# Cross attention unrolled and begun in the last attention slot, expert weight splits moved to ScalarE and VectorE

**Profile.** How to read it: one execution, slowest core, us unless ns; L and a number is a source line. 1 busy time by engine, 2 the same in 40 slices (tenths; PEclk the granted TensorE clock), 3 DMA queues, 4 the chain that set the end, 5 groups by cost and what they waited for, 6 DMA issues and landing times.

```text
span 774.3 us, 25728 instructions
## 1 busy us (share of the span) xinstructions
PE 651.9 (84%) x9669; PEld 555.8 (72%) x9669; DVE 550.9 (71%) x1663; ACT 444.8 (57%) x1664; POOL 423.2 (55%) x385
## 2 busy tenths in 40 slices
PE   1677899999999999999987789937893999699980
PEld 1366788888888888888876567625682899599750
DVE  5969789889889889888744379996843666378322
ACT  3258878778778778778767356516531344244420
POOL 2644868668667667667642411050277760464374
PEclk9979999999999999999999989968968899899995
DMA  8960000000000000000002500000011453355332
GB/s 267 267 202 3 5 3 3 4 3 3 4 3 3 4 3 3 4 3 3 4 2 72 148 1 1 0 1 1 15 52 61 136 162 108 87 156 137 109 80 61
DMA packets 58611, 42.25 MB, mean 55 GB/s; under 512 B 5882, under 2 KB 53762, under 8 KB 58500
## 3 DMA queue, kind: packets, MB, share of 16 engines
q1 hardware_dynamic: 53952, 31.17, 14.0%
q0 software_dynamic: 4096, 8.40, 3.7%
q10 hardware_dynamic: 452, 1.13, 0.4%
HBM read 22.59 MB, written 18.09 MB: 53 GB/s over the span
## 4 chain that ended last, share of the span: by engine, by line
PE 60%; DVE 13%; POOL 10%; issue 9%; ACT 4%; DMA 3%; DVEq 0%; POOLq 0%; ACTq 0%; SPq 0%
PE banks L1262 8%; PE banks L1305 6%; PE banks L1576 5%; PE banks L1219 4%; PE banks L1277 4%; POOL x_rows L486 4%; PE banks L1320 4%; POOL arena_c L503 4%; PE banks L1221 3%; PE banks L1220 3%; PE banks L1285 3%; PE banks L1560 3%; PE banks L1571 2%; PE banks L1328 2%; PE banks L1246 2%
## 5 line engine op out<-in xcount | busy, mean ns | idle before, releaser
L559 ACT ACTIVATE arena_b<-banks,negmax 128x128 f32<-128x128 f32 (+1 forms) x512 | 168.7, 369 | 4.9 <-DVE negmax L870 4.9
L420 POOL TENSOR_TENSOR arena_a<-arena_a 128x1024 f32<-128x1024 f32 x64 | 152.9, 2391 | 29.7 <-DVE arena_a L854 29.7
L426 POOL TENSOR_TENSOR arena_b<-arena_b,rsums 128x384 f32<-128x384 f32 x128 | 103.5, 831 | 94.8 <-DVE rsums L880 94.8
L854 DVE TENSOR_TENSOR arena_a<-banks,tabs 128x1024 f32<-128x1024 f32 x128 | 150.2, 1214 | 1.4 <-PE banks L1221 1.0
L559 ACT ACTIVATION_READ_ACCUMULATOR arena_b<-banks,negmax 128x1 f32 x512 | 121.2, 237 | 0.0
L569 ACT ACTIVATE arena_b<-banks 128x384 f32<-128x384 f32 x128 | 56.8, 500 | 74.1 <-PE banks L1305 73.9
L503 POOL DMA_INDIRECT arena_c<-y_rows,dest x64 | 60.7, 949 | 68.4 <-DMA y_rows<-arena_a 42.1
L486 POOL DMA_INDIRECT x_rows<-arena_c,dest x64 | 62.4, 975 | 56.9 <-DVE dest L1102 37.6
L715 ACT ACTIVATE arena_a<-banks 128x256 f32<-128x256 f32 x90 | 34.5, 384 | 86.1 <-PE banks L1576 67.1
L1262 PE MATMUL banks<-wo_sb,arena_c 128*128 128x128 f32 x512 | 65.8, 283 | 5.6 <-ACT arena_c L577 2.1
L1262 PEld LDWEIGHTS banks<-wo_sb,arena_c 128*128 128x128 f32 x512 | 60.7, 195 | 10.8 <-issue 8.5
(11 more groups left out here) (211 smaller groups left out, 1608.9 us busy)
## 6 DMA issues: line engine op xcount, KB each, us to landing
x_rows<-zeros SPq DMA_DIRECT2D x2, 2880.0 KB, 17.1
arena_a<-x_rows SPq DMA_DIRECT2D x30, 192.0 KB
y_rows<-arena_a SPq DMA_DIRECT2D x30, 192.0 KB, 2.2
xs<-in_x SPq DMA_DIRECT2D x4, 512.0 KB, 11.9
arena_b<-in_w SPq DMA_DIRECT2D x1, 2048.0 KB, 8.3
out_x<-xs SPq DMA_DIRECT2D x8, 256.0 KB, 2.6
x_rows<-arena_c,dest POOLq DMA_INDIRECT x64, 2.2
arena_c<-y_rows,dest POOLq DMA_INDIRECT x64, 2.5
```

What stands on the lines that cost most here:

```text
L420: nc.gpsimd.tensor_tensor(qkT[:, s % 2, a], parts[:, m % 2, 0], parts[:, m % 2, 1], ALU.add).then_inc(rope_done, 1)
L426: nc.gpsimd.tensor_tensor(blocks, blocks, rsums[:, t % 2, a].unsqueeze(2).broadcast_to([P, BLOCKS, HT]), ALU.mult)\
L559: last = nc.scalar.activation(probs[:, t % 2, a, stretch(n)], bank(S_BANK + a)[:, stretch(n)], ACT.Exp, bias=negmax[:, a, n:n + 1], accum_ ...
L854: nc.vector.tensor_tensor(parts[:, m % 2].rearrange("p u h (n t) -> p (u h) n t", t=2 * T)[:, two], raw.unsqueeze(1).broadcast_to([P, 2, G ...
```

**Old kernel.**

- time, median of 3 runs: 778.24 us (774.06 to 781.33)
- profiled execution: time, span: 776.14 us, 774.3 us
- TensorE matmul busy: 651.9 us (84%)
- VectorE busy: 550.9 us (71%)
- ScalarE busy: 444.8 us (57%)
- GpSimd busy: 423.2 us (55%)
- chain of waits, by engine: PE 60%, DVE 13%, POOL 10%, issue 9%, ACT 4%, DMA 3%

**Reference program.**

```python
x = x + attn(layernorm(x))                  # 16 heads of 64, rotary, causal
# cross attention by autocorrelation, 16 heads of 8
Q, K, V = heads(layernorm(x) @ wq), heads(ctx @ wk), heads(ctx @ wv)
corr = irfft(rfft(Q) * conj(rfft(K)))       # along the 128 tokens
top_vals, top_idx = top_k(corr, 4)
w = softmax(top_vals)
out = sum(w[i] * roll(V, top_idx[i]) for i in range(4))   # rolled along the 8 features of a head
x = x + out @ wo
# mixture of experts: 14 routed, top 2, and 2 shared
xf = layernorm(x)
gates = softmax(xf @ router_w); top 2, normalised
x = x + sum(gate[e] * ffn_e(xf)) + ffn_shared0(xf) + ffn_shared1(xf)
# ffn: silu(rmsnorm(xf) * rw @ W1) @ W2, hidden 256
```

**Modification.**

- The loop over groups is unrolled on every engine; the copies of the context on GpSimd are gone.
- The transforms and the projections of group 0 are issued in the last attention slot, and layer norm 2 of the first 24 sequences is made during attention. The last head projections use two banks in turn and stand behind the transpose of group 0's spectrum.
- ScalarE copies both hats at once. GpSimd makes the two cross products of the spectrum, their difference, and the spread of the mixing rows; VectorE keeps the rest.
- GpSimd scales the weights in four parts, in steps 2 to 5. The high part of the split is made by ScalarE, the low part by VectorE, both behind the early shared groups.
- The moments take fewer dependent steps. Both halves' tokens are turned ahead of the first half's ranking, and five shared groups instead of four stand ahead of the tiles.

```diff
-EARLY = HALF_GROUPS
+EARLY = HALF_GROUPS + 1
+CROSS = GROUPS + 3
+LN2_AT = STEPS - 4
+LN2_FIRST = B - 2 * G
...
 # GpSimd
-            for_groups(pool, copies)
-            w1_flat = w1_sb.rearrange("p n f -> p (n f)")[:, 0:W1_COLS]
-            pool.wait_ge(w1_ready, 2)
-            nc.gpsimd.tensor_copy(w1_hi, w1_flat).then_inc(w1_split, 1)
-            pool.wait_ge(w1_split, 1)
-            nc.gpsimd.tensor_tensor(w1_lo, w1_flat, w1_hi.bitcast(F32), ALU.subtract).then_inc(w1_split, 1)
+            def cross_spec(g):
+                pool.wait_ge(hats_ready, g + 1)
+                nc.gpsimd.tensor_tensor(cross_a[:], q3[:, :, im], k3[:, :, re], ALU.mult).then_inc(spec_crossed, 1)
+                nc.gpsimd.tensor_tensor(cross_b[:], q3[:, :, re], k3[:, :, im], ALU.mult).then_inc(spec_crossed, 1)
+                pool.wait_ge(spec_crossed, 2 * (g + 1))
+                pool.wait_ge(spec_step, 2 * (g + 1))
+                nc.gpsimd.tensor_tensor(s3[:, :, im], cross_a[:], cross_b[:], ALU.subtract).then_inc(spec_ready, 1)
+            def spread_mix(g):
+                pool.wait_ge(mix_rows, g + 1)
+                if g >= 1:
+                    pool.wait_ge(mix_turned, g)
+                nc.gpsimd.tensor_tensor(
+                    mix[:], mix_row[:].unsqueeze(3).broadcast_to([P, G, DH, H]),
+                    same_head[:].rearrange("p (d h) -> p d h", h=H).unsqueeze(1).broadcast_to([P, G, DH, H]), ALU.mult)\
+                    .then_inc(mix_ready, 1)
+            W1_PARTS = 4
+            for s in range(CROSS):
+                if s < GROUPS:
+                    cross_spec(s)
+                if 0 <= s - 1 < GROUPS:
+                    spread_mix(s - 1)
+                if 2 <= s < 2 + W1_PARTS:
+                    if s == 2:
+                        pool.wait_ge(e_loaded, 16 * 4)
+                    scale_w1(s - 2)
...
 # ScalarE, in the attention slots and behind the router
+                if t == STEPS:
+                    copy_freq(0)
...
+                if t == STEPS:
+                    copy_hats(0)
+                if t == STEPS - 1:
+                    normalise4(0)
...
             copy_turned(0)
+            deviations(1)
+            scale_odd(1)
             exp_logits(0)
-            shared_silu(0)
-            deviations(1)
-            shared_silu(1)
-            scale_odd(1)
             copy_turned(1)
             exp_logits(1)
-            shared_silu(2)
-            shared_silu(3)
+            for g in range(EARLY):
+                shared_silu(g)
+            w1_flat = w1_sb.rearrange("p n f -> p (n f)")[:, 0:W1_COLS]
+            act.wait_ge(w1_ready, 4)
+            nc.scalar.activation(w1_hi, w1_flat, ACT.Copy).then_inc(w1_split, 1)
...
 # VectorE
+            half_moments(1)
+            scales3(1)
+            scale_even(1)
+            shift_logits(0)
             choose(0)
-            half_moments(1)
+            shift_logits(1)
+            plan(0)
+            choose(1)
             add_shared(0, 4)
-            plan(0)
-            scale_tokens(1)
             add_shared(1, 5)
-            choose(1)
-            add_shared(2, 4)
             plan(1)
-            add_shared(3, 5)
+            for g in range(2, EARLY):
+                add_shared(g, 4 + g % 2)
+            dve.wait_ge(w1_split, 1)
+            nc.vector.tensor_tensor(w1_lo, w1_sb.rearrange("p n f -> p (n f)")[:, 0:W1_COLS], w1_hi.bitcast(F32), ALU.subtract)\
+                .then_inc(w1_split, 1)
...
 # TensorE
+                if t == STEPS:
+                    pe.wait_ge(x_consts, 16 * 8)
+                    pe.wait_ge(ctx_loaded, 16)
+                    transform(0)
...
+                if t == STEPS:
+                    project_hats(0)
...
-            for b in range(B - G, B):
-                project_heads(b)
-            for_groups(pe, correlate)
+            turn_spec(0)
+            project_heads(B - G)
+            project_heads(B - G + 1)
+            transform(1)
+            project_heads(B - G + 2)
+            project_heads(B - G + 3)
+            project_hats(1)
+            correlate(0)
+            for s in range(2, CROSS):
...
             turn_tokens(0)
-            pe.wait_ge(w1_ready, 2)
-            pe.wait_ge(residual2, GROUPS)
-            shared(0, 4)
-            rank(0)
-            pe.wait_ge(logits_shifted, 1)
-            shared(1, 5)
-            turn_tokens(1)
-            pe.wait_ge(shared_added, 1)
-            shared(2, 4)
-            rank(1)
-            pe.wait_ge(shared_added, 2)
-            shared(3, 5)
+            turn_tokens(1)
+            rank(0)
+            pe.wait_ge(w1_ready, 4)
+            shared(0, 4)
+            pe.wait_ge(dest_ready, 1)
+            shared(1, 5)
+            rank(1)
+            for g in range(2, EARLY):
+                pe.wait_ge(shared_added, g - 1)
+                shared(g, 4 + g % 2)
```

More of the change, by code:

```diff
@@ L77, with tokens @@
 HALF_GROUPS = HALF // G
-EARLY = HALF_GROUPS
+EARLY = HALF_GROUPS + 1
+CROSS = GROUPS + 3
+LN2_AT = STEPS - 4
+LN2_FIRST = B - 2 * G
 FIRST_B = TURNS
 CHUNKS = HALF // G
[L83 to L112, removed]
+def tokens(g):
+    return slice(g * G * E, (g + 1) * G * E)
 class Tile:
@@ L202, in decoder_layer @@
         corr_sb = arena_a[:, 0:9 * GT]
-        ctx_a, ctx_b, xn4, khat, spec, specT, ctx_o, val_o, mixT = (corr_sb[:, n * GT:(n + 1) * GT] for n in range(9))
+        hats = corr_sb[:, 0:2 * GT]
+        qhat, khat = hats[:, 0:GT], hats[:, GT:2 * GT]
+        xn4, spec, specT, ctx_o, val_o, mixT = (corr_sb[:, n * GT:(n + 1) * GT] for n in range(2, 8))
         freq = arena_a[:, 9 * GT:11 * GT].rearrange("p (a t) -> p a t", a=2)
@@ L371, in _ @@
                 sp.wait_ge(scattered[half], 16 * TOP_K * HALF)
+                if half == 0:
+                    sp.wait_ge(residual2, GROUPS)
                 for r in range(RING):
@@ L448, in _ @@
                 slot(t)
[L451 to L458, removed]
-                        pool.wait_ge(e_loaded, 16 * 4)
[L461 to L468, removed]
@@ L470, in _ @@
[L470 to L477 removed]
+            re, im = slice(1, DK), slice(DK + 1, 2 * DK)
+            q3, k3, s3 = (w.rearrange("p (g f) -> p g f", g=G) for w in (qhat, khat, spec))
@@ L578, in copy_heads, with deviations2, normalise4, copy_freq @@
                                          bank(EVEN + r).rearrange("p (c m f) -> p c m f", c=2, m=2), ACT.Copy).then_inc(heads_ready, 1)
+            def deviations2(n, b):
+                act.wait_ge(var2_ready, n)
+                nc.scalar.activation(tmp_v[:, b], tmp_v[:, b], ACT.Sqrt).then_inc(std2_ready, 1)
+            def normalise4(g):
+                act.wait_ge(shift_ready, 1 if g * G < LN2_FIRST else 2)
+                if g >= 1:
+                    act.wait_ge(freq_made, g)
+                for n in range(g * G, (g + 1) * G):
+                    nc.scalar.activation(xn4[:, n % G * E:(n % G + 1) * E], xs[:, n * E:(n + 1) * E], ACT.Identity,
+                                         bias=shift[:, n:n + 1], scale=rstd[:, n:n + 1]).then_inc(xn4_ready, 1)
+            def copy_freq(g):
+                act.wait_ge(freq_made, g + 1)
+                if g >= 1:
+                    act.wait_ge(hats_made, g)
+                nc.scalar.activation(freq[:].rearrange("p a t -> p (a t)"), bank(0, 2), ACT.Copy).then_inc(freq_ready, 1)
+            def copy_hats(g):
+                act.wait_ge(hats_made, g + 1)
+                if g >= 1:
+                    act.wait_ge(spec_ready, g)
+                    act.wait_ge(spec_step, 2 * g)
+                nc.scalar.activation(hats, bank(2, 2), ACT.Copy).then_inc(hats_ready, 1)
             def slot(t):
@@ L619, in _ @@
                 slot(t)
[L621 to L660, removed]
@@ L695, in shared_silu @@
                         nc.scalar.activation(hT[:, m, c, :], bank(2 * m + c), ACT.Silu).then_inc(hidden_ready, 1)
-            for_groups(act, correlate, {GROUPS: lambda: deviations(0), GROUPS + 1: lambda: scale_odd(0)})
+            for s in range(1, CROSS - 1):
+                if 0 <= s - 1 < GROUPS:
+                    act.wait_ge(spec_turned, s)
+                    nc.scalar.activation(specT[:], bank(4), ACT.Copy).then_inc(specT_ready, 1)
+                if s < GROUPS:
+                    copy_freq(s)
+                if 0 <= s - 2 < GROUPS:
+                    act.wait_ge(ctx_o_made, s - 1)
+                    nc.scalar.activation(ctx_o[:], bank(6), ACT.Copy).then_inc(ctx_o_ready, 1)
+                if s + 1 < GROUPS:
+                    normalise4(s + 1)
+                if s < GROUPS:
+                    copy_hats(s)
+                if s == GROUPS + 1:
+                    scale_odd(0)
+                if 0 <= s - 2 < GROUPS:
+                    act.wait_ge(val_o_made, s - 1)
+                    nc.scalar.activation(val_o[:], bank(7), ACT.Copy).then_inc(val_o_ready, 1)
+                if 0 <= s - 2 < GROUPS:
+                    act.wait_ge(mix_turned, s - 1)
```

(217 more changed lines are left out.)

247 lines of the change are left out of this document (69 added, 178 removed).

**Effect.** The edit hardly moved the run time (-0.37%).

| | time, median | against the kernel before |
|---|---|---|
| kernel before | 775.60 us (773.03 to 781.33, 20 runs) | |
| changed kernel | 772.52 us (770.33 to 779.27, 20 runs) | ratio 0.9963, 95% interval 0.9947 to 0.9979 |

A forecast was written before the change was run, and what follows sets the result against it. The kernel was taken as a serial chain: cross attention, router plan, GpSimd's scatters, expert tiles, gathers. Early start, steady groups, splits, held steps and late split summed as 778.2 - 12 - 2 - 11 + 4 + 1 = 758 us, range 750 to 767.

The forecast's parts named there:

- Removal of the splits from GpSimd: End of cross attention: with GpSimd's split subtraction gone, TensorE's idle time in front of the values shrinks, counted as 11 us.
- The wait: TensorE's idle 12.90 us in front of the values at the end of cross attention; 11 us counted as gain.
- The early start: Start of cross attention: group 0's transforms and hats go inside the last attention slot, gaining about 12 us.
- about 12 us are left as gain: Some 20 us between last attention products and group 0's transpose, with head projections of about 8 us now behind it.
- The steady groups: Cross attention, 8.51 us a group: VectorE gives steps to GpSimd, TensorE's work stays; 0.3 us a group, 2 us in all.
- steps held by GpSimd: Cross attention: GpSimd's short steps and four weight scalings can hold VectorE's steps on SBUF; a loss of 4 us.
- The router's order: Router: both halves' tokens turned ahead of the first plan; its sum comes out about even, so no term.
- The split ahead of the tiles: Before the expert tiles: fifth shared group and split, about 15 us, must fit before the scatters land; 0 to 4 lost, 1 taken.
- What the plan gains passes to the end almost whole: From router plan through GpSimd's 64 scatters, expert tiles and gathers: an earlier plan shortens the kernel by almost as much.
- TensorE stood idle: Ahead of the expert tiles, until the last first-half scatter lands at 597.9: TensorE idled about 11 us of that time.
- the terms named for a slower kernel: GpSimd holds VectorE 2.5 us in eight groups, split delays tiles 7 us, router path 6 us longer: 782 us; slower 0.03.

**Why the prediction was wrong.**

The main cause of the measured outcome: with the split of the expert weights off GpSimd, cross attention ended 9.9 us earlier, and two other parts of the same change gave most of that back. Half 1's router work, put ahead of half 0's ranking, made the stretch from the last sum of cross attention to the first scatter plan 4.8 us longer than before. The split's subtraction, now on VectorE, held one of the scatters, and the scatters took 2.8 us longer. 2.4 us reached the first expert tile. The whole change took 772.5 us, against 775.6 us of the kernel before. With the splits alone moved the kernel took 771.9 us, with the whole change but the old order of the router 766.1 us, and with the whole change but the subtraction in 14 pieces 769.9 us; the kernel before took 776.4 us beside these three. The two last gains do not simply add up: with the old order the held scatter is one of half 1, for which the first tiles do not wait.

- **Removal of the splits from GpSimd, forecast at 11 us: right in the mechanism, 9 to 10 us in size.** The last sum of cross attention begins 9.9 us earlier in the whole change; with the splits alone moved it begins 10.7 us earlier, of which 1.3 us were there before the edit could act. The wait was VectorE's mix, the spreading of the mixing rows, which took 7.77 us instead of 0.69 us while GpSimd's subtraction ran. The Trainium skill, "SBUF — State Buffer", section "Who interferes with whom", says that VectorE and GpSimd share a pair of SBUF ports under an exclusive lock, and that a VectorE instruction with two SBUF inputs contends with a GpSimd instruction that reads SBUF. The trace agrees: the mix began 0.5 us behind the subtraction and ended 0.5 us behind its end.
- **The early start, forecast at 12 us: wrong, and the largest miss.** With the start put back behind attention the kernel took 772.3 us, against 772.5 us. The step that failed is "about 12 us are left as gain". It took the distance between the last attention products and the first transpose as waiting that could be cut, and did not ask what the moved work would push. The last attention products came 8.9 us later. 0.8 us of it was there ahead of the moved work, 2.7 us came in the slot in which ScalarE now made layer norm 2's square root, with two table loads of 1.28 us each, and 5.2 us in the last slot, with the transforms, the hats and their copies in it. The transpose of group 0 still came 9.9 us earlier, but the head projections, 9.1 us of TensorE's time, then stood behind it. At the transpose of group 1 the two kernels were even (448.6 and 448.8 us).
- **The steady groups, forecast 2 us faster, and 4 us taken off for steps held by GpSimd: together about right, by two misses that cancel.** From group 2's transpose to group 7's the changed kernel took 46.0 us, against 44.1 us before, so the steady groups became 1.9 us slower, as the two terms together say. The slowest one, 11.0 us where the others take about 8.9 us, has GpSimd's first scaling of the weights in it, which held a short VectorE step for 1.8 us. But group 2 came 3.0 us sooner behind group 1 than before (8.9 and 12.0 us), which no term had; why was not tried.
- **The router's order, "its sum comes out about even": wrong.** It was put at nothing without a sum. From the last sum to the first plan it took 27.2 us, against 22.4 us before, and 20.0 us when the order alone was put back. In the changed kernel half 0's logits were ready at 527.7 us, but VectorE had half 1's moments and scaling ahead of them, and ScalarE half 1's square root and scaling, and then a table load of 1.28 us: the exponential came 4.6 us later. The ranking then stood 2.6 us behind half 1's tokens on TensorE, whose granted clock had fallen to 0.50 while it waited for them. The 2.4 us between 22.4 and 20.0 us are not of the order: 0.7 us is the shorter chain of moments between choice and plan (2.4 and 1.7 us), and 1.7 us lie ahead of the logits; neither was tried by itself.
- **The split ahead of the tiles, forecast at 1 us for coming late: another mechanism, and about 3 us.** It did not come late in the changed kernel, where it ended at 588.3 us and the last scatter began at 593.3 us. VectorE's subtraction, on two operands in SBUF, held one of the scatters on the critical path: 4.18 us instead of 0.97 us. Cut into 14 pieces it held none, the time from the plan to the first tile fell from 49.0 to 46.1 us, and the kernel took 769.9 us instead of 772.5 us. That VectorE and GpSimd hold each other had been in the profile before, from the other side. With the router's old order, and so an earlier plan, the split does seem to come late, by about 4 us.
- **What the plan gains passes to the end almost whole: right behind the first tile, wrong ahead of it.** The plan came 5.2 us earlier, the first tile 2.4 us and the end 3.1 us. With the router's order put back it was 12.4, 8.6 and 7.7 us, with the splits alone moved 10.2, 4.7 and 5.0 us. Only the variant with the subtraction in pieces passed it on whole from the plan to the tile (3.3 and 3.4 us).

Two smaller readings were off. TensorE stood idle for 12.3 us ahead of the first tile in the kernel before, and for 9.7 us up to the landing of the last scatter, not 11 us. And the terms named for a slower kernel, 20, 7 and 6 us with the 4 and the 1 us taken out, add up to 786 us and not to 782 us. The forecast also started 2.6 us above the kernel before's median of 20 runs; its gain of 20 us stands against 3.1 us measured.

**What to carry to other kernels.**

Work moved ahead into a pipelined stage is not free: look where the stage's own last step lands, here 8.9 us later, and not only at the hole that was closed behind it. When two halves are worked one after the other and the first half's result starts a long serial queue (here 64 scatters), look on every engine at what of the second half stands ahead of that result, and follow the result's chain step by step. A long GpSimd instruction held a VectorE instruction with two operands in SBUF, and a long VectorE instruction of that kind held an indirect DMA of GpSimd: cut the long one into pieces, or place it where the other engine is not critical.

**What the runs showed of the hardware.**

- A TENSOR_TENSOR of VectorE on two SBUF operands held an indirect DMA of GpSimd until it ended: 3.53 to 4.33 us in four kernels instead of 0.97 us, beside VectorE instructions of 3.9 us. Beside fourteen pieces of about a third of a microsecond the scatters took 1.03 to 1.06 us. The section "Who interferes with whom" of the Trainium skill's "SBUF — State Buffer" reports a probe in which `tensor_tensor` did not stall DMA, and infers that it takes only the read interface of the shared pair while descriptor generation needs the write interface. The runs here differ, and the measurement decides. These DMAs read their row numbers from SBUF, which may be the difference; it was not tried.
- With the splits alone moved, the first scatter started 3.1 us behind the plan that released it, in the other kernels 0.9 us. GpSimd had waited 41.9 us there, against 25.5 to 37.6 us elsewhere. Why is open.
- TensorE's granted clock stayed at 0.50 to 0.52 from 534 to 549 us in the changed kernel, though its matmuls filled nearly all of that time, after 7 us in which it was busy for 1.78 us; with more work in those 7 us it was back at 1.00 from 534 us on.
